# Shared and routed experts of a decoder layer merged into one stage of 128 steps, in fp32r products

**Profiler page.** One profiled execution on the slowest core, in us unless ns is written; L12 is line 12 of the kernel. 1 busy time (PEld: TensorE's weight loads), 2 busy tenths in 40 slices (PEclk: granted clock), 3 DMA queues, 4 the chain that ended last, 5 costly groups with the idle time before them and its releaser, 6 DMA issues. The chain is left out here.

```text
span 2111.4 us, 28647 instructions
## 1 busy us (share of the span) xinstructions
PE 1889.4 (89%) x10565; PEld 1351.2 (64%) x10565; DVE 1034.6 (49%) x1961; ACT 631.3 (30%) x1263; POOL 768.5 (36%) x686
## 2 busy tenths in 40 slices
PE   6788885699999999996994899999969999999997
PEld 3466664455555555544662788888858888888885
DVE  8488774566656556543896555545511111111111
ACT  4222221255555555552353312222101111111110
POOL 0244454766666666530000322222112233223232
PEclk9899897699999999998997999999979999999999
DMA  8344446333344444305875311221169999999996
GB/s 324 114 164 160 155 149 172 88 86 88 84 93 90 93 88 94 81 25 175 274 276 209 110 60 60 74 86 60 40 240 321 325 329 324 324 327 329 323 327 158
DMA packets 161046, 364.10 MB, mean 172 GB/s; under 512 B 21972, under 2 KB 58966, under 8 KB 148568
## 3 DMA queue, kind: packets, MB, share of 16 engines
q1 hardware_dynamic: 138424, 304.90, 43.9%
q0 software_dynamic: 20992, 49.30, 10.4%
q10 hardware_dynamic: 1536, 8.66, 1.0%
HBM read 256.77 MB, written 103.72 MB: 171 GB/s over the span
## 5 line engine op out<-in xcount | busy, mean ns | idle before, releaser
L1801 PEld LDWEIGHTS r_p<-r_xt,r_w 128*128 128x128 f32 (+1 forms) x3072 | 351.6, 184 | 31.9 <-issue 29.9
L751 DVE TENSOR_REDUCE c_mx<-c_unit 128x2 f32<-128x832 f32 x256 | 252.9, 1020 | 211.4 <-PE c_unit L918 211.0
L1801 PE MATMUL r_p<-r_xt,r_w 128*128 128x128 f32 (+1 forms) x3072 | 354.0, 276 | 1.4 <-ACT r_xt L1774 0.7
L838 ACT ACTIVATE c_e<-c_ps 128x512 f32<-128x512 f32 x416 | 244.6, 602 | 241.1 <-PE c_ps L932 213.6
L1693 POOL DMA_INDIRECT out<-r_y,r_added_to x64 | 101.6, 1588 | 353.5 <-remote 315.9
L710 POOL TENSOR_TENSOR c_es<-c_e 128x512 f32<-128x512 f32 x128 | 163.9, 1301 | 167.3 <-ACT c_e L838 167.3
L703 POOL DMA_INDIRECT c_rows<-kv_scratch,c_rowidx x208 | 201.1, 967 | 60.1 <-issue 55.9
L1732 DVE TENSOR_TENSOR r_h<-r_silu,r_p 128x256 f32<-128x256 f32 x64 | 26.9, 421 | 330.4 <-ACT r_silu L1768 330.4
L932 PE MATMUL c_ps<-c_q,c_kt 104*128 104x512 f32 x384 | 170.5, 457 | 5.8 <-ACT c_e L838 3.4
L1810 PE MATMUL r_py<-r_w,r_h 128*128 128x512 f32 (+1 forms) x384 | 175.4, 593 | 0.0
L1767 ACT ACTIVATE r_silu<-r_p 128x256 f32<-128x256 f32 x64 | 24.6, 384 | 468.0 <-PE r_p L1801 468.0
(11 more groups left out here) (212 smaller groups left out, 3419.0 us busy)
## 6 DMA issues: line engine op xcount, KB each, us to landing
r_w<-w SPq DMA_DIRECT2D x64, 1408.0 KB, 6.9
r_w<-w SPq DMA_DIRECT2D x64, 512.0 KB, 7.4
kv_scratch<-b_kvrow SPq DMA_DIRECT2D x32, 512.0 KB, 3.2
c_q<-qh_scratch SPq DMA_DIRECT2D x64, 256.0 KB, 5.4
r_w<-w SPq DMA_DIRECT2D x64, 192.0 KB, 9.5
a_x<-x SPq DMA_DIRECT2D x8, 1024.0 KB, 9.5
xnt_scratch<-a_xt ACTq DMA_DIRECT2D x8, 1024.0 KB, 6.8
b_x<-xnt_scratch SPq DMA_DIRECT2D x8, 1024.0 KB, 6.3
```

The source lines that it names most:

```text
L751: nc.vector.tensor_reduce(mx[:, h, 2 * m:2 * m + 2, j], unit_of("scores", g, h, p)[:, :, 0:SLOTS], AX_X, ALU.max).then_inc(s1_read, 1)
L838: nc.scalar.activation(e[:, tt % 2, n], ps[at % 2][:], ACT.Exp, scale=SCALE).then_inc(exp_done, 1)
L1801: last = nc.tensor.matmul(bank[0:size, c * P:(c + 1) * P], w13[:, s, k, start + at:start + at + size], xt[:, b, k * P:(k + 1) * P], start= ...
```

**Starting point.**

| quantity | value |
|---|---|
| median of three runs | 2107.86 us |
| profiled execution, its own time / its span | 2113.23 us / 2111.4 us |
| PE busy | 1889.4 us (89%) |
| PEld / DVE / ACT / POOL busy | 1351.2 / 1034.6 / 631.3 / 768.5 us |
| moved by DMA | 364.10 MB, mean 172 GB/s |
| mean granted TensorE clock | 0.951 |
| first matmul of the shared expert / of the routed experts | 1166.6 us / 1560.1 us |

**Reference program.**

```python
x = x + attention(layernorm(x), ...)
x = x + ffn(layernorm(x), gate_w, w1, w2, w3, sw1, sw2, sw3)

# ffn, xf = 4096 x 512
scores = softmax(xf @ gate_w.T)                 # 64 experts
gate_vals, idx = top_k(scores, 6)
# buf[e]: the first 128 tokens that chose expert e, a zero row where there are fewer
xe = xpad[buf]                                  # 64 x 128 x 512
h = silu(xe @ w1[e].T) * (xe @ w3[e].T)         # 64 x 128 x 352
ye = h @ w2[e].T                                # 64 x 128 x 512
routed = sum over the 6 of gate_val * ye
z = (silu(xf @ sw1.T) * (xf @ sw3.T)) @ sw2.T   # 704 wide inside
return routed + z
```

**Patch.** The shared and the routed stage become one, `feed_forward`, unrolled into 128 steps of 128 tokens: 64 shared steps (32 tiles of tokens x 2 halves of the inner width) and 64 routed ones. 17 shared steps come first, then the rest are spread among the experts. In every step the tokens stand still in TensorE and the weights move, in three fp32r products, for the shared and for the routed experts alike; the inner activation is then transposed and split. The routed weights, plain fp32 before, are now split into high parts on ScalarE and low parts on VectorE as they arrive, into rings of 6 chunks (up) and 4 chunks (down). The output projection stores x1 straight into the output, and both kinds of results are added to it by indirect DMA, 96 in all, each after the one before. The 16 rounds of ranking run on 128 partitions of 2048 values in place of 64 of 4096.

```diff
-        x1_dram = t["x1"].rearrange("(b u j p) d -> b u p j d", b=B, p=P, j=4)
+        x1_dram = t["out"][0:N].rearrange("(b u j p) d -> b u p j d", b=B, p=P, j=4)
...
+            sp.dma_start(t["out"][N:N + P], zero[:, 0:D]).then_inc(pad_stored, 16)
...
-def shared_experts(nc, t):
...
-def routed_experts(nc, t):
...
+def feed_forward(nc, t):
+
+    CHUNKS = ((0, P), (P, P), (2 * P, INTER - 2 * P))
+    TILE_PARTS = 2
+    SHARED_STEPS = TILES * TILE_PARTS
+    BEFORE = 17
+    ROUNDS = CAPACITY // 8
+    RING13, RING2 = 6, 4
...
+        raw13 = sb("f_raw13", [P, 2, KD, 2 * INTER])
+        raw2 = sb("f_raw2", [P, 2, 3, D])
+        w13 = [sb(f"f_w13_{part}", [P, RING13, 2 * INTER], F32R) for part in ("high", "low")]
+        w2 = [sb(f"f_w2_{part}", [P, RING2, D], F32R) for part in ("high", "low")]
...
+        up = [ctx.enter_context(nc.psum_tensor(f"f_up{n}", [P, 2, 512], F32)) for n in range(2)]
+        px, ph, py, pz = psum("f_px"), psum("f_ph"), psum("f_py"), psum("f_pz")
...
+        ROUTED, TILE_PART = "routed", "shared"
+        sequence = [(TILE_PART, s) for s in range(BEFORE)]
+        placed = BEFORE
+        for r in range(EXPERTS):
+            sequence.append((ROUTED, r))
+            while placed - BEFORE < (r + 1) * (SHARED_STEPS - BEFORE) // EXPERTS:
+                sequence.append((TILE_PART, placed))
+                placed += 1
+        STEPS = len(sequence)
+        step_of = {what: i for i, what in enumerate(sequence)}
...
+            for r in range(2):
+                sp.wait_ge(sup_low, KD * (r + 1))
+                load13(r, t["w13"][r])
+                sp.wait_ge(sdown_low, 3 * (r + 1))
+                load2(r, t["w2"][r])
+            for i in range(STEPS):
+                tile, after, before = tile_begun(i + 1), routed(i + 1), routed(i - 2)
+                if i == 0:
+                    sp.wait_ge(xs_low, 1)
+                    load_x(2)
+                if tile is not None and tile + 2 < TILES:
+                    sp.wait_ge(xs_low, tile + 1)
+                    load_x(tile + 2)
+                if after is not None and after + 2 < EXPERTS:
+                    sp.wait_ge(w13_low, KD * (after + 1))
+                    load13(after + 2, t["w13"][after + 2])
+                if before is not None and before + 2 < EXPERTS:
+                    sp.wait_ge(w2_low, 3 * (before + 1))
+                    load2(before + 2, t["w2"][before + 2])
...
+            def low_xs(tile):
+                pool.wait_ge(xs_high, tile + 1)
+                nc.gpsimd.tensor_tensor(xs[1][:, tile % 2], xraw[:, tile % 2], xs[0][:, tile % 2].bitcast(F32), ALU.subtract).then_inc(xs_low, 1)
+
+            def gather(r):
+                if r == 0:
+                    pool.wait_ge(rows_found, 6)
+                if r >= 3:
+                    pool.wait_ge(x_turned, r - 2)
+                    pool.wait_ge(weighed, r - 2)
+                nc.gpsimd.indirect_dma_start(xe[:, r % 3], None, t["xrow"], bass.IndirectOffsetOnAxis(row_at[:, r:r + 1], 0)).then_inc(gathered[r % 3], 16)
+
+            def scatter(what, ready, rows, source):
+                n = link_of[what]
+                pool.wait_ge(ready, what[1] + 1)
+                if n:
+                    pool.wait_ge(scattered, 16 * n)
+                nc.gpsimd.indirect_dma_start(t["out"], bass.IndirectOffsetOnAxis(rows[:, what[1]:what[1] + 1], 0), source, None, compute_op=ALU.add).then_inc(scattered, 16)
+
+            def step(i):
+                tile, ahead, expert, ended = tile_begun(i + 1), routed(i + 4), routed(i - 3), tile_ended(i - 3)
+                if tile is not None:
+                    low_xs(tile)
+                if ahead is not None:
+                    gather(ahead)
+                if expert is not None:
+                    scatter((ROUTED, expert), y_done, row_at, y[:, expert % 2])
+                if ended is not None:
+                    scatter((TILE_PART, ended), z_done, token_at, z[:, ended % 2])
+
...
+            def low_w13(r, k):
+                at = (KD * r + k) % RING13
+                dve.wait_ge(w13_high, KD * r + k + 1)
+                nc.vector.tensor_tensor(w13[1][:, at], raw13[:, r % 2, k], w13[0][:, at].bitcast(F32), ALU.subtract).then_inc(w13_low, 1)
+            def low_w2(r, c):
+                at, rows = (3 * r + c) % RING2, chunk_rows(c)
+                dve.wait_ge(w2_high, 3 * r + c + 1)
+                nc.vector.tensor_tensor(w2[1][rows, at], raw2[rows, r % 2, c], w2[0][rows, at].bitcast(F32), ALU.subtract).then_inc(w2_low, 1)
+            def rank(n):
+                now = slice(8 * n, 8 * n + 8)
+                if n == 0:
+                    dve.wait_ge(order_in, 32)
                 else:
+                    dve.wait_ge(ranked, 2 * n)
+                nc.vector.max(best[:, now], order).then_inc(ranked, 1)
+                dve.wait_ge(ranked, 2 * n + 1)
+                nc.vector.match_replace(order, best[:, now], order, 0.0).then_inc(ranked, 1)
...
+            def scale(r):
+                dve.wait_ge(down_done, step_of[ROUTED, r] + 1)
+                if r >= 2:
+                    dve.wait_ge(scattered, 16 * (link_of[ROUTED, r - 2] + 1))
+                dve.wait_ge(weighed, r + 1)
+                nc.vector.tensor_scalar(y[:, r % 2], py[:], weight[:, r % 4:r % 4 + 1], None, ALU.mult).then_inc(y_done, 1)
+            def low_xr(r):
+                if r >= 4:
+                    dve.wait_ge(y_done, r - 3)
+                nc.vector.tensor_copy(weight[:, r % 4:r % 4 + 1], xe[:, r % 3, D + r:D + r + 1]).then_inc(weighed, 1)
+                dve.wait_ge(xr_high, r + 1)
+                nc.vector.tensor_tensor(xr[1][:, r % 2], px[:], xr[0][:, r % 2].bitcast(F32), ALU.subtract).then_inc(xr_low, 1)
+            def multiply(i):
+                dve.wait_ge(silu_done, i + 1)
+                if i >= 2:
+                    dve.wait_ge(h_turned, i - 1)
+                nc.vector.tensor_tensor(h[:, i % 2, 0:INTER], silu[:, i % 2], up[i % 2][:, 1, 0:INTER], ALU.mult).then_inc(h_done, 1)
+            def low_ht(i):
+                dve.wait_ge(ht_high, i + 1)
+                nc.vector.tensor_tensor(ht[1][:, i % 2], ph[:, 0:3 * P], ht[0][:, i % 2].bitcast(F32), ALU.subtract).then_inc(ht_low, 1)
+            def step(i):
+                here = i < STEPS
+                if routed(i - 3) is not None:
+                    scale(routed(i - 3))
+                if routed(i + 1) is not None:
+                    dve.wait_ge(gathered[routed(i + 1) % 3], 16 * (routed(i + 1) // 3 + 1))
+                    low_xr(routed(i + 1))
+                if routed(i - 2) is not None:
+                    low_w2(routed(i - 2), 2)
+                if routed(i + 1) is not None:
+                    low_w13(routed(i + 1), 2)
+                    low_w13(routed(i + 1), 3)
+                if routed(i + 2) is not None:
+                    low_w13(routed(i + 2), 0)
+                    low_w13(routed(i + 2), 1)
+                if 0 <= i < ROUNDS - 2:
+                    rank(i + 2)
+                if here:
+                    multiply(i)
+                if 1 <= i <= STEPS:
+                    low_ht(i - 1)
+                if i == ROUNDS - 3:
+                    list_tokens()
+                    find_rows()
+                if routed(i - 1) is not None:
+                    low_w2(routed(i - 1), 0)
+                    low_w2(routed(i - 1), 1)
+            nc.vector.memset(h[:, :, INTER:], 0.0).then_inc(padded, 1)
+            dve.wait_ge(consts, 48)
+            nc.vector.tensor_copy(token_at[:], token_row[:]).then_inc(padded, 2)
+            for k in range(KD):
+                low_sup(0, k)
+            for k in range(KD):
+                low_sup(1, k)
+            for c in range(3):
+                low_sdown(0, c)
+            for c in range(3):
+                low_sdown(1, c)
+            for n in range(2):
+                rank(n)
+            for i in range(STEPS + 3):
+                step(i)
...
+            def high_w13(r, k):
+                chunk = KD * r + k
+                if k == 0:
+                    act.wait_ge(raw13_in[r % 2], 16 * (r // 2 + 2))
+                if chunk >= RING13:
+                    act.wait_ge(up_done, step_of[ROUTED, (chunk - RING13) // KD] + 1)
+                nc.scalar.copy(w13[0][:, chunk % RING13], raw13[:, r % 2, k]).then_inc(w13_high, 1)
+            def high_w2(r, c):
+                chunk, rows = 3 * r + c, chunk_rows(c)
+                if c == 0:
+                    act.wait_ge(raw2_in[r % 2], 32 * (r // 2 + 2))
+                if chunk >= RING2:
+                    act.wait_ge(down_done, step_of[ROUTED, (chunk - RING2) // 3] + 1)
+                nc.scalar.copy(w2[0][rows, chunk % RING2], raw2[rows, r % 2, c]).then_inc(w2_high, 1)
+            def high_xr(r):
+                act.wait_ge(x_turned, r + 1)
+                if r >= 2:
+                    act.wait_ge(up_done, step_of[ROUTED, r - 2] + 1)
```

(202 more changed lines are left out.)

372 lines of the change are left out of this document (78 added, 294 removed).

**Estimate beforehand.** TensorE was taken to bound both merged stages: first matmul at 1167 us, 20 us late start, 845 us of steps, 10 us where routed steps follow each other and 20 us tail make 2062 us; range 2010 to 2135 us.

**Effect.** Faster: a run takes 2.6% less time than it did.

The kernel after the change takes 2055.26 us (median of four runs, 2049.55 to 2059.24) against 2108.72 us before (2107.39 to 2114.97); the ratio is 0.9739, with a 95% interval of 0.9707 to 0.9770. The profiled execution took 2059.24 us, with a span of 2057.4 us.

The account below looks back on a forecast made before the run.

Parts of the forecast that it names:

- 845 us of steps: Merged stage: 64 shared steps of 6.3 us and 64 routed steps of 6.9 us, 845 us together.
- TensorE bounds the merged stage: Both stages that the change merges: TensorE bounds them, busy 340 of 360 us (shared) and 498 of 511 us (routed).
- Step lengths of 6.3 and 6.9 us: Merged stage: 24 matmuls 3.8 us, 9 matmuls 2.0 us, three transposes 0.5 us; a routed step adds four transposes, 0.6 us.
- The shared stage's matmuls now take about as long as before: Shared steps: matmul time about unchanged; what falls is plain fp32, from 8.3 to 6.9 us per expert.
- Splitting the routed weights: ScalarE and VectorE: with the rest, 8 and 9 us per pair of steps, against TensorE's 13.2 us.
- 20 us of late start: Stage start: two ranking rounds, 2.2 us per maximum, stand ahead of the first multiply and hold TensorE back about 20 us.
- where two routed steps follow each other: Merged stage, at routed steps directly behind routed steps: 10 us added to the total.
- The way to the other side: In-order engines stall one another, by weight loads per short matmul or awaited additions: 0.6 us per step, 2138 us; slower 0.26.
- barely: Additions to the output, 7 to 8 us each with full DMA queues: 1.5 per pair just fit in 13.2 us.

**Why the prediction was right.**

The forecast was 2062 us, faster, in a range of 2010 to 2135 us; measured were 2055.26 us. The main cause of the gain is that a routed expert costs TensorE 6.6 us in place of 8.33 us, because its products are made in three fp32r passes in place of plain fp32, and that mixing with shared steps removes what would otherwise hold it: the loads of the routed weights. Neither half does it alone. With the mixed order and plain fp32 the kernel took 2127.95 us; with fp32r and the two kinds of steps apart it took 2163.38 us, at 8.52 us per expert and, from 1700 us on, with the DMA engines 97 to 99% busy and ScalarE waiting for weights. Both are slower than the kernel before. Not all of the 1.7 us saved per expert is fp32r: with plain fp32 in the mixed order an expert costs TensorE 8.0 us (a pair of a shared and a routed step took 14.4 us against 13.04 us), so about 0.3 us came with the new arrangement, in which the tokens stand still, and 1.4 us with fp32r.

The balance between the two profiled executions (2111.4 and 2057.4 us), read from the timelines; the lengths of undisturbed steps are the means of the run in which VectorE made the low part of the shared tokens, so that TensorE never waited for GpSimd:

| part | before, us | after, us | difference |
|---|---|---|---|
| first matmul of the shared work | 1166.6 | 1175.4 | +8.8 |
| first three steps, over their normal length | | 11.0 | +11.0 |
| shared work | 372 | 64 x 6.47 = 414 | +42 |
| from the last shared matmul to the first routed one | 21.5 | none | -21.5 |
| routed work | 533 | 64 x 6.57 = 421 | -112 |
| six long steps, waits for GpSimd and slow clock behind them | | 19.2 | +19 |
| behind the last up matmul, less what of the last step falls into it (2.4) | 18.3 | 20.0 - 2.4 | -0.7 |
| sum | | | -53 |

The two profiled executions differ by 54.0 us. That the total came out within 7 us is in part luck: the forecast had 845 us of steps where 835 us were measured, and 10 us of holes between steps where 19 us were, and the two errors cancel.

Point by point:

- TensorE bounds the merged stage: right. It was 100% busy from 1200 to 1600 us at full clock, and in the run with plain fp32 it was 100% busy too, at full clock, and the kernel took 73 us longer.
- Step lengths of 6.3 and 6.9 us, 13.2 us a pair: 13.04 us measured. The terms were off in opposite ways: nine matmuls of 512 columns took 2.19 us where 2.0 were put, the transposes 0.25 and 0.35 us where 0.5 and 0.6 were put. A transpose in a full stream costs about 0.085 us by its starts; the price taken for it, 0.17 us, was a busy time per transpose, which holds the overlap with the work behind as well. Taken so, the four transposes of a routed step in the full stream of the changed kernel are still 0.15 us each (38.4 us for 256).
- "The shared stage's matmuls now take about as long as before": missed. The shared work takes 414 us where it took 372. A matmul of 352 columns costs 0.160 us, 0.46 ns per column, against 0.227 us or 0.44 ns at 512 columns, and the transposes of the inner activation are new. The sum was made from the step lengths, so it was not harmed.
- Splitting the routed weights at 0.7 us on ScalarE and 0.8 us on VectorE per 704 columns, 8 and 9 us per pair of steps: 0.78 and 0.94 us; ScalarE was busy for 58 to 60% and VectorE for 73 to 76% of the undisturbed stretches, 7.7 and 9.8 us per pair. Both stay below TensorE's 13 us, as forecast. What the prediction did not say is how much the mixing carries here: with routed steps back to back and three quarters of the up weights' traffic taken away, VectorE was 98.7% busy and held the step at 7.4 us.
- 20 us of late start, put down to two rounds of ranking ahead of the first multiply: the first matmul came 8.8 us later than before and the first three steps took 11.0 us over their length, so the size holds, but the account does not, and that it came to 20 us is luck. A round took 4.7 us, so that two are 9.4 us; three stood there, for 14 us. The rest came from a wait that was not named: VectorE stood 21 us for a 16 KB table that landed 15 us after its issue. With that wait moved behind the splits, the first multiply came 7.4 us sooner, counted from the stage's first load, and the kernel took 2047.74 us.
- 10 us lost "where two routed steps follow each other": this is the step that failed. No such loss is in the trace; each of the 17 routed steps that follow another took 6.64 or 6.65 us. In its place stood 19 us in six long steps, because GpSimd, waiting in order for an addition to land, made the low part of the shared tokens late, for which TensorE waited 12.8 us in all. With that low part made by VectorE the kernel took 2041.17 us.
- The way to the other side, 0.6 us more in each step: of its two forms, a weight load for each matmul did not hold the 352-column matmuls (0.160 us each), and the additions held TensorE only in those six steps. That 1.5 additions per pair of steps fit "barely" was right: in the second half one was issued every 8.6 us, 13.0 us for 1.5 of them, which is as long as the pair itself; those of routed results landed 7.7 us after their issue in the median.

**What to carry to other kernels.**

Before crediting a cheaper product to a stage, list the next limits and their lengths: here TensorE fell from 8.3 to 6.6 us per expert, with transfers at about 8.5 us (slower clock included) and VectorE at 7.4 us behind it, and the cheaper product became a gain only because steps without those costs were mixed in. An engine that waits in order for transfers to land should make nothing that the bounding engine needs soon. And put the wait for a small table where its first reader is, not at the head of an engine's program.

**What the runs showed of the hardware.**

The instruction on GpSimd that issues an indirect DMA was longer where VectorE subtracted two SBUF operands beside it. With the shared steps all ahead of the routed ones and a quarter of the up weights loaded, the timeline of VectorE and GpSimd repeats this in nearly every routed step:

```profile
1801.21 4.41 POOL L1489 DMA_INDIRECT f_scratch<-xrow_scratch,f_row_at  x1 [0.30 <-issue]
1801.48 3.29 DVE L1529 TENSOR_TENSOR f_w_low<-f_raw,f_w_high 128x704 fp32r<-128x704 f32 x4
...
1805.93 2.40 POOL L1496 DMA_INDIRECT out<-f_y,f_row_at  x1 [0.30 <-issue]
```

The gather took 0.99 us in the median in the kernel before, 1.46 us in the changed one, 2.81 us with the steps apart and all weights loaded, and here 4.41 us, with its end 0.85 us behind that of four subtractions in a row; GpSimd's spans are rough, but the addition behind it starts only after that end. The Trainium skill, SBUF — State Buffer, section Who interferes with whom, has a `tensor_tensor` with both inputs in SBUF contend with GpSimd's reads, and infers that the writing of descriptors is spared. The first half agrees with this trace, where the gather's instruction reads its row numbers from SBUF (f_row_at). The second half this trace does not decide: the instruction that issues the gather grew from 0.99 to 4.41 us, but whether in reading its row numbers or in writing descriptors no run here shows. That VectorE's subtractions are the cause was seen only by their place in time and not isolated by a run.

A wait of TensorE can cost again behind it. In the changed kernel, around the wait of 4.56 us that ended at 1759.5 us:

```profile
core 0: us, PE busy (x) PEld busy (x) DVE busy (x) ACT busy (x) POOL busy (x), PEclk, DMA share, GB/s
1740.00:1754.00 14.00, 14.00 (x82) 12.89 (x81) 9.39 (x16) 7.05 (x13) 6.33 (x4) 1.00 0.92 247
1759.50:1765.00 5.50, 5.49 (x19) 5.50 (x20) 3.03 (x4) 0.00 (x0) 3.26 (x2) 0.50 0.93 257
1766.00:1780.00 14.00, 14.00 (x84) 12.97 (x83) 8.57 (x15) 7.68 (x15) 4.13 (x3) 1.00 0.68 179
```

The granted clock was 0.50 (1.2 GHz) for 5.5 us after the wait, without another hole in TensorE's work, and 1.00 (2.4 GHz) before and after. Pairs of matmuls of 352 columns started 0.59 us apart in place of 0.32 us, and the step took 9.4 us in place of 6.5. The same followed the wait of 3.85 us that ended at 1985.6 us, but not those of 1.36 and 3.0 us that ended at 1630.3 and 1889.9 us, behind which the granted clock stayed at 1.00.
